# The first four tiles of a convolution-and-feed-forward kernel, put in another order

## What was changed

Tiles 0 to 3 get another order; from tile 4 on nothing changes. TensorE runs 10 and 8 idle matmuls around the first turn of the context. Tile 0's band comes straight from the reversed kernel in SBUF (each head from one partition) and not from its copy in DRAM. Tile 0's head 0 does blocks 0 and 1 first, as soon as half 0 of the products is there. Signs of `w1` stand ahead of their sums on ScalarE, pair 1's sum goes to VectorE, and the turns and placements of the pairs are spread otherwise. Tile 0's fold of head 0 comes after another multiplication. In tile 2 the bias factors come ahead of the products on GpSimd; `w2`'s signs 12 to 15 move into tile 3, ahead of its rounding. The loads are reordered.

```diff
-        summed_by_vector = [0, 13, 14, 15]
+        summed_by_vector = [0, 1, 13, 14, 15]
...
+            def load_first_band():
+                for head in range(2):
+                    whole = kern_rev[head:head + 1, :]
+                    src = bass.AP(tensor=whole.tensor, offset=whole.offset, ap=[list(whole.ap[0]), [1, P], [1, L]])
+                    sp.dma_start(band[0][:, head], src).then_inc(band_loaded[0][head], 16)
...
+            sp.dma_start(c_in[0][:], rows_of(ctx, 0)).then_inc(c_loaded[0], 16)
             sp.dma_start(cent[0:H, :], ssm_kernel).then_inc(kern_in, 16)
             sp.dma_start(D_col[:], D.rearrange("(h a) -> h a", a=1)).then_inc(kern_in, 16)
-            sp.dma_start(c_in[0][:], rows_of(ctx, 0)).then_inc(c_loaded[0], 16)
             sp.dma_start(x_in[0][:], rows_of(x, 0)).then_inc(x_loaded[0], 16)
+            sp.wait_ge(kern_step, 2)
+            load_first_band()
+            sp.dma_start(kern_dram[:], kern_rev[:]).then_inc(kern_stored, 16)
+            load_weights(range(0, 2))
+            load_x_and_c(0, 1, False)
             sp.dma_start(b1_cols[:], b1.rearrange("(p n) -> p n", p=P)).then_inc(b1_in, 16)
-            sp.wait_ge(kern_step, 2)
-            sp.dma_start(kern_dram[:], kern_rev[:]).then_inc(kern_stored, 16)
-            load_weights(range(0, 1))
+            load_weights(range(2, 4))
             sp.wait_ge(kern_stored, 16)
-            load_band(0, 0, False)
...
+                if isinstance(j, int) and t == 0 and head == 0 and blocks[0] == 0:
+                    pe.wait_ge(band_loaded[p][head], 16)
+                    pe.wait_ge(prod_ready[0], 1)
+                    pe.wait_ge(c_squared, 1)
...
+            def multiply_ones(count):
+                for _ in range(count):
+                    nc.tensor.matmul(ps_f[1][:, 0:P], ident[:], ones[:], start=True, stop=True)
+
             pe.wait_ge(pads_set, 2)
+            multiply_ones(10)
             turn_c(0, 0)
+            multiply_ones(8)
...
+                if start == 0:
+                    convolve_head(*now, 0, range(0, 2))
+                    turn_q(*now, False)
                 convolve_head(*now, 0, range(2, 4))
...
                 if start == 0:
+                    place_q(*now, False)
                     sign_weights(range(1, 2))
-                    sum_weights(range(1, 2))
-                    place_q(*now, False)
+                    place_c(*nxt)
+                    square_c(*nxt, attend)
                     sign_weights(range(2, 3))
-                    sum_weights(range(2, 3))
+                    make_q(*nxt)
+                    sign_weights(range(3, 4))
+                    sum_weights(range(2, 4))
+                    place_q(*nxt, False)
+                    return
...
                 if start == 2:
                     make_q(*nxt)
-                    sum_and_sign(range(10, 12))
+                    sum_and_sign(range(9, 11))
                     centre(*one)
-                    sum_and_sign(range(12, 13))
+                    sum_and_sign(range(11, 12))
                     place_factors(*two_, False)
-                    sum_and_sign(range(13, 14))
+                if start == 3:
+                    sum_and_sign(range(12, 16))
...
-                if start == 2:
-                    sum_and_sign(range(14, 16))
...
             pe_.tensor_tensor(power_first[:], ones[:, 0:1], minus_half[:], ALU.pow).then_inc(power_warm, 1)
+            make_rstd1(0, 0)
             multiply_c(0, 0, 1)
-            make_rstd1(0, 0)
...
-                if start == 3:
+                if start in (2, 3):
                     bias_factors(*two_, second)
                 if prepare:
                     multiply_c(*nxt, 0, attend)
                     multiply_c(*nxt, 1)
...
+            def first_tile(j, p):
+                now, nxt, further = (before(j, p, n)[:2] for n in (0, -1, -2))
+                sum_weights(1)
+                dve.wait_ge(z_cleared, 2)
+                multiply_q(*now, 0, 0)
+                stats1(*nxt)
...
+                multiply_q(*now, 0, 1)
+                make_shift1(*nxt)
+                place_weights(range(0, 2))
+                split_b1()
+                multiply_q(*now, 1, 0)
+                fold(*now, 0, False)
+                multiply_q(*now, 1, 1)
+                fold(*now, 1, False)
+                place_weights(range(2, 4))
...
```

More of the change, by code:

```diff
@@ L145, in build @@
         abs_dump = sb("abs_dump", [P, 2 * L], BF16)
-        summed_by_vector = [0, 13, 14, 15]
-        summed_by_scalar = [1, 2, 3, 4, 5, 6, 7, 8, 9, 10, 11, 12]
+        summed_by_vector = [0, 1, 13, 14, 15]
+        summed_by_scalar = [2, 3, 4, 5, 6, 7, 8, 9, 10, 11, 12]
         w_dump = sb("w_dump", [P, 2 * L], BF16)
@@ L434, in iteration @@
                 load_residual(j, p)
+                if t == 3:
+                    turn_w2(range(12, 2 * W_PAIRS))
                 if t > 3:
@@ L439, in iteration @@
                     load_x(j + 1, p)
-                if t == 3:
-                    turn_w2(range(13, 2 * W_PAIRS))
                 turn_g(0)
@@ L455, in drain, with load_bias_rows @@
                     sp.wait_ge(stored[p], 16 * TILES // 2)
+            def load_bias_rows():
+                sp.wait_ge(b1_stored, 16)
+                sp.wait_ge(pads_set, 5)
+                for n in range(NCH):
+                    whole = b1_dram[0]
+                    src = bass.AP(tensor=whole.tensor, offset=whole.offset + n * L, ap=[[0, 3], [INNER, 3], [1, L]])
+                    sp.dma_start(bias_rows[n * GROUP:n * GROUP + 9, :], src).then_inc(bias_in, 16)
+            sp.dma_start(c_in[0][:], rows_of(ctx, 0)).then_inc(c_loaded[0], 16)
@@ L461, in _ @@
+            load_x_and_c(0, 1, False)
             sp.dma_start(b1_cols[:], b1.rearrange("(p n) -> p n", p=P)).then_inc(b1_in, 16)
-            sp.wait_ge(kern_step, 2)
-            sp.dma_start(kern_dram[:], kern_rev[:]).then_inc(kern_stored, 16)
-            load_weights(range(0, 1))
+            load_weights(range(2, 4))
             sp.wait_ge(kern_stored, 16)
-            load_band(0, 0, False)
-            load_weights(range(1, 2))
-            load_x_and_c(0, 1, False)
-            load_weights(range(2, 4))
@@ L470, in _ @@
             load_band(0, 1, False)
-            load_weights(range(4, 8))
+            load_weights(range(4, 6))
             load_x_and_c(1, 0)
+            load_weights(range(6, 8))
             load_residual(0, 0, False)
-            load_weights(range(8, 9))
+            load_band(1, 0)
             sp.wait_ge(b1_step, 5)
             sp.dma_start(b1_dram.rearrange("j (p n) -> p j n", p=P), b1_parts[:]).then_inc(b1_stored, 16)
-            load_weights(range(9, 11))
-            load_band(1, 0)
@@ L479, in _ @@
[L479 to L486, removed]
-            load_residual(0, 1, False)
-            load_x_and_c(1, 1)
@@ L489, in _ @@
[L489 to L492, removed]
+            load_x_and_c(1, 1)
+            load_weights(range(8, 10))
+            load_residual(0, 1, False)
+            load_bias_rows()
+            load_weights(range(10, 12))
+            load_band(1, 1)
+            load_weights(range(12, 14))
             sp.dma_start(b2_all[:], b2.rearrange("(a n) -> a n", a=1).to_broadcast([P, L])
                          ).then_inc(b2_in, 16)
-            load_band(1, 1)
@@ L496, in _ @@
             load_residual(1, 0)
             load_x_and_c(2, 0)
-            turn_w2(range(10, 13))
+            load_weights(range(14, 16))
+            turn_w2(range(8, 12))
             pipeline(sp, iteration, drain)
@@ L526, in convolve_head @@
                 t = 2 * j + p
+                if isinstance(j, int) and t == 0 and head == 0 and blocks[0] == 0:
+                    pe.wait_ge(band_loaded[p][head], 16)
+                    pe.wait_ge(prod_ready[0], 1)
+                    pe.wait_ge(c_squared, 1)
                 if blocks[0] == 2:
-                    pe.wait_ge(band_loaded[p][head], 16 * j + 16)
+                    if head == 1 or not (isinstance(j, int) and t == 0):
+                        pe.wait_ge(band_loaded[p][head], 16 * j + 16)
                     if head == 0:
@@ L681, in iteration @@
                     turn_c(*nxt)
+                if start == 0:
+                    convolve_head(*now, 0, range(0, 2))
+                    turn_q(*now, False)
                 convolve_head(*now, 0, range(2, 4))
                 if start == 0:
-                    turn_q(*now, False)
                     turn_weights(range(0, 1))
-                if start in (1, 2):
+                if start < 3:
                     turn_c(*nxt)
@@ L691, in iteration @@
                     turn_attention(*one)
-                if start == 1:
[L693 to L701, removed]
+                if start < 2:
+                    turn_weights(range(1, 2) if start == 0 else range(4, 5))
+                if start:
+                    convolve_head(*now, 0, range(0, 1))
```

(118 more changed lines are left out.)

## The program it belongs to

```python
kv  = einsum('bhil,bhjl->bijhl', ctx, ctx)
y   = causal_conv(kv, ssm_kernel) + kv * D
x   = x + einsum('bijhl,bhil->bjhl', y, layernorm(x))
def bit_linear(x, w, b, dim_in):
    x_q = activation_quant(simple_rms_norm(x, dim_in))
    return einsum('bsd,od->bso', x_q, sign(w) * mean(abs(w))) + b
h   = gelu(bit_linear(layernorm(x), w1, b1, 512))      # w1: 2048 x 512
out = x + bit_linear(h, w2, b2, 2048)                  # w2: 512 x 2048
```

## Baseline

| what | before |
|---|---|
| time, median of 3 runs | 349.71 us (348.49 to 350.32) |
| the profiled execution's own time | 350.13 us |
| its span | 348.4 us |
| mean granted TensorE clock | 0.988 |
| busy: TensorE | 316.9 us (91%) |
| busy: VectorE | 291.6 us (84%) |
| busy: ScalarE | 245.3 us (70%) |
| busy: GpSimd | 238.1 us (68%) |
| first half of a fold (L1201), x32 | mean 1118 ns |
| TensorE's first convolution product of tiles 0, 1, 2, 3 | 10.97, 28.57, 44.13, 68.90 us |
| the first turn of tile 4's context on TensorE | 92.66 us |

### Its profile

One profiled execution on the slowest core, in us unless ns is written; L12 is line 12 of the kernel. 1 busy time (PEld: TensorE's weight loads), 2 busy tenths in 40 slices (PEclk: granted clock), 3 DMA queues, 4 the chain that ended last, 5 costly groups with the idle time before them and its releaser, 6 DMA issues.

```text
span 348.4 us, 6281 instructions
## 1 busy us (share of the span) xinstructions
PE 316.9 (91%) x1604; PEld 204.8 (59%) x1604; DVE 291.6 (84%) x730; ACT 245.3 (70%) x432; POOL 238.1 (68%) x330
## 2 busy tenths in 40 slices
PE   1799777769999999999999999999999999998974
PEld 0576555346675757575766667575747575653432
DVE  3589898968789897979797979989797979699872
ACT  3497956496868778786858686868877785844951
POOL 4354969558687878786978878787878786654320
PEclk9999999898999999999999999999999999999998
DMA  5999799208663544637181726263554622220112
GB/s 163 295 361 321 195 282 188 91 0 173 150 132 93 129 113 94 147 72 169 34 202 35 164 76 129 82 140 101 110 131 90 151 62 60 52 41 2 30 32 60
DMA packets 53953, 43.14 MB, mean 124 GB/s; under 512 B 38348, under 2 KB 38384, under 8 KB 53936
## 3 DMA queue, kind: packets, MB, share of 16 engines
q1 hardware_dynamic: 53936, 42.95, 49.5%
HBM read 29.73 MB, written 4.29 MB: 98 GB/s over the span
## 4 chain that ended last, share of the span: by engine, by line
PE 71%; DVE 17%; POOL 4%; issue 3%; ACT 3%; DMA 1%; SPq 0%; DVEq 0%; ACTq 0%; POOLq 0%
PE ps_y L542 38%; PE ps_f L647 12%; PE ps_f L586 6%; PE ps_y L586 6%; POOL prod L1033 2%; DVE folded_head L1201 2%; DVE gmaxs L1285 2%; DVE z L1190 2%; PE ps_t L509 2%; PE ps_t L556 2%; PE ps_t L520 2%; DVE folded_head L1202 1%; DVE w1s L1389 1%; DVE z L1184 1%; PE ps_f L594 1%
## 5 line engine op out<-in xcount | busy, mean ns | idle before, releaser
L542 PE MATMUL ps_y<-prod,band 128*128 128x288 f32 x640 | 170.9, 417 | 6.3 <-POOL prod L1033 4.6
L542 PEld LDWEIGHTS ps_y<-prod,band 128*128 128x128 f32 x640 | 118.9, 194 | 37.3 <-DMA band<-kern_reversed 5.0
L1033 POOL TENSOR_TENSOR prod<-c_ext 128x1024 f32<-128x1024 f32 x31 | 73.8, 2403 | 7.8 <-ACT c_ext L796 7.7
L1041 POOL TENSOR_TENSOR folded_head<-folded_head 128x352 f32<-128x352 f32 (+1 forms) x62 | 50.4, 834 | 27.7 <-DVE folded_head L1202 27.7
L1184 DVE TENSOR_TENSOR z<-ps_y,q_ext 128x384 f32<-128x384 f32 x64 | 35.4, 553 | 25.9 <-PE ps_y L542 24.6
L647 PE MATMUL ps_f<-w2s,gq_t 128*128 128x512 bf16 x208 | 47.2, 379 | 0.0
L1190 DVE TENSOR_TENSOR z<-ps_y,q_ext 128x512 f32<-128x512 f32 x64 | 43.5, 680 | 0.0
L881 ACT ACTIVATE g<-g,rounder,to_int 128x1024 f32<-128x1024 f32 x27 | 33.3, 1235 | 4.9 <-DVE to_int L1252 4.9
L1285 DVE TENSOR_REDUCE gmaxs<-g 128x1 f32<-128x512 f32 x56 | 34.8, 674 | 1.2 <-ACT g L856 1.2
L1201 DVE TENSOR_TENSOR folded_head<-z 128x704 f32<-128x704 f32 x32 | 35.8, 1118 | 0.0
L865 ACT ACTIVATE w_dump<-g 128x512 bf16<-128x512 f32 x56 | 34.9, 628 | 0.0
(11 more groups left out here) (167 smaller groups left out, 503.2 us busy)
## 6 DMA issues: line engine op xcount, KB each, us to landing
band<-kern_reversed SPq DMA_DIRECT2D x32, 256.0 KB, 3.8
w_stage<-in_L_ffn_w SPq DMA_DIRECT2D x10, 512.0 KB, 8.8
c_in<-in_ctx SPq DMA_DIRECT2D x16, 256.0 KB, 3.7
x_in<-in_x SPq DMA_DIRECT2D x16, 256.0 KB, 3.6
x_res<-in_x SPq DMA_DIRECT2D x16, 256.0 KB, 4.1
out<-y_out SPq DMA_DIRECT2D x16, 256.0 KB, 2.9
y_out<-in_L_ffn_w SPq DMA_DIRECT2D x2, 512.0 KB, 7.8
gq_t<-in_L_ffn_w SPq DMA_DIRECT2D x2, 512.0 KB, 8.4
```

Of the source, the lines that this page charges most:

```text
L542: last = nc.tensor.matmul(ps_y[lb][:, SKIP:NPR], band[p][:, head, at:at + P], prod[p][:, mb, head, SKIP:], start=(mb == 0), stop=(mb == lb))
L1033: pe_.tensor_tensor(*products_of(p, half), ALU.mult).then_inc(prod_ready[half], 1)
L1041: pe_.tensor_tensor(into, into, other, ALU.add).then_inc(sum_step, 1)
```

## Expected

In tiles 0 to 3 no single engine bounds, but a chain of hand-overs; gains of 3.2, 1.8 and 2.9 us sum to 7.9, 6.5 kept as gaps partly hide one another: 349.71 to 343.2 us, range 338.5 to 354.

## Timing with the edit

Slower: a run takes 4.7% more time than it did.

The changed kernel takes 366.04 us (median of 4 runs, 365.74 to 366.35) against 349.21 us before (4 runs, 348.49 to 350.32): a ratio of 1.047, 95% interval 1.044 to 1.050. The profiled execution took 365.74 us, with a span of 364.0 us and a mean granted clock of 0.961.

The account below looks back on a forecast made before the run.

Parts of the forecast that it names:

- the start: Tile 0's first products: idle matmuls and blocks 0 and 1 first give 2.2 us plus about 1 us of wait, 3.2 us.
- the fold: Tile 0's fold, 2.96 us against a mean of 1.12, should lose about 1.8 us on VectorE when moved.
- the end of tile 2: TensorE's waits for bias factors (2.58 us) and late c_ext (3.20 us): half of them goes, 2.9 us.
- the strongest way to the other side: Tile 0's band read from one partition at 22.6 GB/s, 11.6 us; tile 1 about 7.5 us late, 356 us; slower: 0.29.

## Looking back

### Why the prediction was wrong

The forecast was 343.2 us, with a range up to 354: it counted 3.2 us at the start, 1.8 at the fold and 2.9 at the end of tile 2, and kept 6.5 us of their sum. Measured were 366.04 us, against 349.21 before.

**The main cause.** Tile 0's band, 256 KB for each of two heads, is read out of one SBUF partition per head, and that read runs at 28.5 GB/s. The heads land 12.1 and 20.7 us after their issue, and the loads next behind them in the one queue land 17 to 20 us later than before, above all the first pair of weights (28.3 us; before, its sign began at 8.21). With only the band put back to DRAM, behind the copy of the kernel and the first weights as before, the kernel took 349.74 us (0.9995 of the kernel before); with only the band taken from SBUF in the old order, 364.53 us (1.043); with the same bytes taken from 128 partitions, 346.42 us. The one thing makes the loss: 14.4 us when it is put into the old order, 16.3 us when it is taken out of the new one.

**The step that failed** was to cost that read at the DRAM read's 3.8 us in the sum, and to name the slow read only as the strongest way to the other side, at 356 us. That rival had the right mechanism, a queue held up by a slow read out of one partition, and nearly the right size of the read: 22.6 GB/s and 11.6 us a head, from the best slice over 16 engines, against 28.5 GB/s and 12.1 us to the first landing. That the two rates are so near is in part luck: the working gave the read one engine's share, but in the trace the 16 engines were busy for 86% of the time, on average, from 6 to 26 us. No row of the kernel before showed a read out of one partition, so a fast one had no row for it either. The Trainium skill, page "SBUF — State Buffer", section "Door 1: The DMA port swizzle (why `[64,N]` ≈ `[32,N]`)", gives 27.6 GB/s for partitions 0 to 3, one port. The trace agrees within a few per cent (28.5). That it is a port and not a partition no run here shows.

**The rival's price was too small too**: tile 1 was put 7.5 us late and 356 us in all, but its first product came at 46.53 in place of 28.57 us, 18 us late. One thing missed is the order on another engine: ScalarE signs the first weight pair before it makes tile 0's q. The pair lay behind the slow read, so TensorE waited for q until 30.16 us with the band's first head long there. With those two instructions swapped the kernel took 361.78 us, 4.3 us less. But tile 1's first product still came 14.5 us late then (43.02 us), so most of the shortfall is the queue itself: by the rival's own figures two heads at 11.6 us in place of 3.8 delay what follows by 15.6 us, of which it counted 7.5 and did not say why.

**The start** (3.2 us expected from the faster rate and the earlier first product) was given back. With the band from DRAM the 14 products of blocks 2 and 3 did take 3.56 us in place of 5.84 (no run has the idle matmuls alone). But blocks 0 and 1, now first, began at 12.35 us, where the first product before began at 10.97. The wait there had been put down to GpSimd's half of the products; the band had landed only at 10.7 us too, so not waiting for GpSimd gains nothing unless the band comes earlier. It came later: the loads now put the context ahead of the convolution's kernel, the reversed kernel is complete at 5.42 in place of 3.48 us, and the band is issued at 7.19 in place of 6.59 us and lands 5.1 us after that in place of 4.1. So VectorE started its first multiplication at 18.04 in place of 18.25 us. It could not have begun before 17.90 us anyway: the sum of the second weight pair, which the change gave to VectorE ahead of that multiplication, ends then. In the changed kernel itself the idle matmuls bought nothing: after the waits of 7.74 and 9.56 us the 14 products took 5.63 us, with the granted clock at 0.5 of full speed (1.2 GHz) in the third and fourth of the page's 40 slices (18 to 36 us).

**The fold** (1.8 us expected) did get short, 0.88 us in place of 2.96, and another instruction took over its wait. In both orders GpSimd multiplies for 4.7 us at that time. Before, the fold ran into it; now VectorE's subtraction for the bias, on 16 numbers per partition, takes 2.28 us in place of 0.17, and ends at 25.71 us with GpSimd's second product (20.99 + 4.69 = 25.68). The place of the wait changed, not its length. The Trainium skill, page "SBUF — State Buffer", section "SBUF: two separate sides", has VectorE's operations with two SBUF inputs and GpSimd's that read SBUF shut each other out for a whole instruction. The trace agrees (25.71 and 25.68 us).

**The end of tile 2** (2.9 us expected) came in part. With the band from DRAM, TensorE's waits of 2.58 us for factors and 3.20 us for c_ext are gone or 0.36 us, and tile 3's first product begins at 64.66 in place of 68.90 us; but a new wait of 3.97 us for VectorE's multiplication in tile 3 takes most of it back, since VectorE first makes the sums (3.46 us), the maxima (2.45 us) and the scale of tile 0's activations, until 73.38 us. In that kernel's profiled run, of 347.13 us, 3.0 us remain at tile 4 (89.67 in place of 92.66 us); in its median of 349.74 us nothing does.

**The sum** of gaps was read from TensorE and ScalarE, whose waits were shadows of VectorE: with the band from DRAM, VectorE was at its weight sums of tile 2 at 64.71 us, before at 64.44. Shorter waits elsewhere could not bring tiles 0 to 2 forward while VectorE had the same work and the same collision to go through: from 30 to 50 us it was busy for 19.7 us there, and for 18.7 of the 20 before. With the band's bytes taken from 128 partitions the kernel came out some 3 us below the one before (346.42 us), so about half of the 6.5 is there once the band is early; where it comes from no trace shows.

### What to carry to other kernels

Before a transfer is costed by another one's landing, count the partitions at its source as well as at its destination: 256 KB landed in 2.5 us out of 128 partitions and in 12.1 and 20.7 us out of one. A slow transfer in the one queue is paid by everything issued behind it and by whatever stands behind that in another engine's program order, so look for the instruction that needs late data and stands ahead of one that doesn't. Then sum the gain on the engine that is busy nearly without a gap, here VectorE, not over the waits of those that wait for it.

### What the runs showed of the hardware that was not expected

- A slow transfer stops the issuing engine too: SyncE's issues behind the band took 6.84 and 9.77 us, while the same two issues took 0.43 us each in the kernel before, and 0.59 and 0.43 us behind the copy out of 128 partitions.
- An SBUF source of 128 partitions was even faster than DRAM here: 2.5 us to landing against 3.8 in the median, and 3.1 at the least, for the bands that the kernel before read from DRAM.
- An operation on 16 numbers per partition (0.17 us) took 2.28 us when it met a GpSimd product.
